# Paged attention with two layers on one core: squares moved between engines, page requests re-split, and several small steps re-ordered

**Profiler page.** How to read it: one execution, slowest core, us unless ns; L and a number is a source line. 1 busy time by engine, 2 the same in 40 slices (tenths; PEclk the granted TensorE clock), 3 DMA queues, 4 the chain that set the end, 5 groups by cost and what they waited for, 6 DMA issues and landing times. The chain is left out here.

```text
span 1526.9 us, 33847 instructions
## 1 busy us (share of the span) xinstructions
PE 1257.1 (82%) x8000; PEld 1101.2 (72%) x8000; DVE 809.5 (53%) x2012; ACT 762.4 (50%) x2188; POOL 951.1 (62%) x1136
## 2 busy tenths in 40 slices
PE   3478888888689888888877888888869898888889
PEld 3367777777568777777666777777767787777787
DVE  5365545556545555554646554545555555545544
ACT  3265455455445545554545555445545555555541
POOL 4456666676657666675756666666767676776700
PEclk8789999999999999999989999999999999999999
DMA  8876777777766777776767677776677666666621
GB/s 280 254 200 196 209 204 208 207 209 205 214 172 185 211 204 201 214 196 183 221 183 204 194 210 209 209 202 198 196 217 209 190 173 191 186 189 198 201 72 55
DMA packets 393826, 300.04 MB, mean 197 GB/s; under 512 B 45970, under 2 KB 349362, under 8 KB 393524
## 3 DMA queue, kind: packets, MB, share of 16 engines
q1 hardware_dynamic: 294564, 195.48, 44.0%
q0 software_dynamic: 24576, 67.14, 15.4%
q10 hardware_dynamic: 74544, 35.88, 8.3%
HBM read 271.28 MB, written 29.14 MB: 197 GB/s over the span
## 5 line engine op out<-in xcount | busy, mean ns | idle before, releaser
L1321 POOL DMA_INDIRECT v_rows<-in_kv,step_idx x512 | 539.1, 1053 | 170.2 <-issue 136.7
L871 ACT ACTIVATE soft<-soft,min_all 128x544 f32<-128x544 f32 x256 | 191.2, 747 | 400.3 <-DVE min_all L1083 222.7
L621 PE MATMUL O<-pT,v_rows 128*128 128x128 f32 x2048 | 287.6, 285 | 82.1 <-ACT pT L858 52.0
L621 PEld LDWEIGHTS O<-pT,v_rows 128*128 128x128 f32 x2048 | 266.9, 196 | 116.7 <-ACT pT L858 70.1
L199 PE MATMUL SX<-kT,qT_hi 128*128 128x288 f32 (+1 forms) x1024 | 231.2, 315 | 84.1 <-ACT kT L845 45.1
L1083 DVE CUSTOM_DVE_ANT_0 soft<-SX,mask 128x544 f32<-128x544 f32 x256 | 184.4, 720 | 188.9 <-remote 130.2
L199 PEld LDWEIGHTS SX<-kT,qT_hi 128*128 128x128 f32 x1024 | 166.1, 194 | 105.7 <-issue 74.7
L1341 POOL TENSOR_TENSOR rstd<-meansq,minus_half 128x4 f32<-128x4 f32 (+1 forms) x96 | 95.2, 992 | 205.2 <-DVE meansq L1071 204.3
L1090 DVE TENSOR_TENSOR soft<-soft,rden 128x544 f32<-128x544 f32 x256 | 212.5, 830 | 8.8
L1099 DVE TENSOR_TENSOR oT_lo<-O,oT_hi 128x128 fp32r<-128x128 f32 x256 | 74.0, 289 | 262.7 <-ACT oT_hi L865 215.0
L858 ACT ACTIVATE pT<-PT 128x640 f32<-128x640 f32 x256 | 178.3, 696 | 63.1 <-remote 38.1
(11 more groups left out here) (231 smaller groups left out, 2171.8 us busy)
## 6 DMA issues: line engine op xcount, KB each, us to landing
kT<-kT_pages SPq DMA_DIRECT2D x1536, 64.0 KB
kT<-kT_pages ACTq DMA_DIRECT2D x512, 64.0 KB
mask<-mask_rows SPq DMA_DIRECT2D x64, 272.0 KB
kT_pages<-stage SPq DMA_DIRECT2D x24, 512.0 KB
stage<-in_wqkv SPq DMA_DIRECT2D x22, 512.0 KB
x_raw<-in_xT SPq DMA_DIRECT2D x32, 256.0 KB
v_rows<-in_kv,step_idx POOLq DMA_INDIRECT x512
stage<-in_wo SPq DMA_DIRECT2D x16, 512.0 KB
```

What stands on the lines that cost most here:

```text
L621: nc.tensor.matmul(O[:, 0:P], v_rows[:, b, c, h * D:(h + 1) * D], pT[:, c * P:(c + 1) * P], start=c == 0, stop=False)
L871: nc.scalar.activation(probs[:, p % 2, 0:KEYS], scores[:, p % 2, :], ACT.Exp, bias=min_all[:, p:p + 1], scale=-1.0, accum_out=den[:, p:p + ...
L1321: G.indirect_dma_start(v_rows[:, b, c, :], None, v_half[:, :], bass.IndirectOffsetOnAxis(ap=step_idx[:, b * LC + c:b * LC + c + 1], axis=0 ...
```

**Timings so far.**

| what | before |
|---|---|
| time, median of 3 runs | 1518.09 us (1515.87 to 1526.91) |
| profiled execution, its own time and its span | 1528.75 us, 1526.9 us |
| granted TensorE clock over the span | 0.968 |
| TensorE matmul, weight load busy | 1257.1 us (82%), 1101.2 us (72%) |
| VectorE busy | 809.5 us (53%) |
| ScalarE busy | 762.4 us (50%) |
| GpSimd busy | 951.1 us (62%) |
| moved by DMA | 300.04 MB, mean 197 GB/s |
| SyncE page requests, ScalarE page requests | 1536, 512, of 64.0 KB |
| SyncE's wait for the finished y tile | 82.1 us in all, 24 times |

**Computes.**

```python
def _L0_cond_ref(x, Wq, Wk, Wv, Wo, q_norm_w, k_norm_w, k_cache, v_cache, block_table, cache_seqlens):
    q = jnp.einsum('bsd,ed->bse', x, Wq).reshape(bsz, seqlen, HQ, D)      # k and v in the same way
    q = _rmsnorm(q, q_norm_w)          # t * rsqrt(mean(t * t) + EPS) * w
    k = _rmsnorm(k, k_norm_w)
    pos = cache_seqlens[:, None] + jnp.arange(seqlen)[None, :]
    q = _rope(q, pos)
    k = _rope(k, pos)
    kc = k_cache[block_table].reshape(bsz, L, HK, D)                      # L = 16 pages x 32
    vc = v_cache[block_table].reshape(bsz, L, HK, D)
    k_all = jnp.concatenate([kc, k], axis=1)
    v_all = jnp.concatenate([vc, v], axis=1)
    ...
    scores = jnp.einsum('bqhd,bkhd->bhqk', q, k_all) * SCALE
    scores = jnp.where(valid[:, None, None, :], scores, -1e+30)
    probs = jax.nn.softmax(scores, axis=-1)
    o = jnp.einsum('bhqk,bkhd->bqhd', probs, v_all)
    return jnp.einsum('bse,de->bsd', o.reshape(bsz, seqlen, HQ * D), Wo)

x = x + _L0_cond_ref(...)
x = x + _L1_cond_ref(...)              # dense layer, two of eight experts of rank 16
```

**Modification.**

1. The squares of a projected block, and their sums, are made on VectorE (`tensor_tensor_reduce`) instead of ScalarE (`activation` with Square).
2. Of each row's 16 pages SyncE requests 13 and ScalarE 3 (12 and 4 before); ScalarE's requests stand at other pairs.
3. The copy of the new keys into the key tile (`fill_slots(i + 1, 0)`) stands ahead of the query copy and the exponential at pair 5.
4. The output of the seventh pair is rounded by ScalarE ahead of the exponential; the splits of the units stand one or two pairs later.
5. The cached rows that a unit is made of are requested right after the store of the unit before, not at the start of the tile.
6. The division of the probabilities is a `tensor_scalar` instead of a `tensor_tensor` with a broadcast operand.
7. At the start, weights and page lists are requested and stored ahead of the last four unit stores; some VectorE steps change place.

```diff
--- before.py
+++ after.py
@@ -70,7 +70,7 @@
     UNIT_PAGES = PAGES // UNITS
     UNIT_TILES = range(1, 1 + UNITS // 2)
-    SP_PAGES = 12
+    SP_PAGES = 13
     ACT_PAGES = NPP - SP_PAGES
     PAGE_BYTES = D * 2 * GK * PSIZE * 4
@@ -229,8 +229,10 @@
         UNIT_AT = (2, 6)
+        t_turns = lambda t: not isinstance(t, int) or t in UNIT_TILES
         def unit_at(t, p):
-            if isinstance(t, int) or p not in UNIT_AT:
+            if isinstance(t, int) and t not in UNIT_TILES or p not in UNIT_AT:
                 return None
             return 2 * t - 2 + UNIT_AT.index(p)
@@ -240,9 +242,9 @@
             def group(g, final):
                 body(g, 0, final)
-                with eng.Fori(1, 1 + UNITS // 2) as t:
+                with eng.Fori(1, UNITS // 2) as t:
                     body(g, t, final)
-                for t in range(1 + UNITS // 2, TILES):
+                for t in range(UNITS // 2, TILES):
                     body(g, t, final)
@@ -374,9 +376,6 @@
             def load_kn(n, g, u, k):
-                if k == 0:
-                    sp.wait_ge(sm["w_lo_ready"], g * HALVES)
-                    sp.nop(nofuse=True)
                 sp.wait_ge(sm["ku_done"], n - 1)
                 sp.nop(nofuse=True)
@@ -408,17 +407,19 @@
             sp.wait_ge(sm["mask_made"], 1)
             sp.dma_start(mask_dram[:, :], y_tile.bitcast(BF16)[0:BATCH, 0:KEYS]).then_inc(sm["mask_stored"], 16)
-            for u in range(UNITS):
+            for u in range(4):
                 store_unit(u, 0, u, True)
+            for half in range(2):
+                sp.wait_ge(sm["w_lo_ready"], half + 1)
+                load_half(0, 4 + half)
             sp.wait_ge(sm["list_ready"], GROUPS)
             for half in range(2):
                 sp.dma_start(page_dram[half * 2 * TILES:(half + 1) * 2 * TILES, :].rearrange("(a t) n -> a (t n)", a=1),
                              lists[half]).then_inc(sm["list_stored"], 16)
+            for u in range(4, UNITS):
+                store_unit(u, 0, u, True)
             sp.wait_ge(sm["list_stored"], 32)
             load_list(0)
-            for half in range(2):
-                sp.wait_ge(sm["w_lo_ready"], half + 1)
-                load_half(0, 4 + half)
             sp.wait_ge(sm["mask_stored"], 16)
             for half in range(2):
@@ -428,6 +429,9 @@
                 if b % 2 == 0:
                     read_pages(0, b // 2)
+                if b == 2:
+                    sp.wait_ge(sm["pages_read"], 1)
+                    load_list(1)
                 for j in range(SP_PAGES):
                     fetch_page(sp, b, j, page[b % 2 * SP_PAGES + j])
@@ -436,8 +440,6 @@
                     next_half(0, 6)
                     next_half(0, 7)
-            sp.wait_ge(sm["pages_read"], 1)
-            load_list(1)
             sp.wait_ge(sm["y_init"], 16)
             sp.wait_ge(sm["trig"], 2 + ROWS)
@@ -448,7 +450,7 @@
                 gn, tn = next_tile(g, t)
                 ending = not final and fixed and t == TILES - 1
-                turning = not final and not fixed
+                turning = not final and t_turns(t)
                 n_unit = UNITS + g * UNITS
                 if not (final and fixed and t >= TILES - 2):
@@ -456,9 +458,6 @@
                 sp.dma_start(y_tile[:, :], y_rows[bass.ds(t, 1), :, :].rearrange("a p n -> p (a n)")
                              ).then_inc(sm["y_in"], 16)
-                if turning:
-                    for k in range(2):
-                        load_kn(n_unit + 2 * t - 2 + k, g + 1, 2 * t - 2 + k, k)
                 if ending:
                     sp.wait_ge(sm["ku_stored"], (g + 2) * 16 * UNITS)
@@ -475,13 +474,15 @@
                 if not last:
                     load_pages(i + 1, 1)
-                if turning:
-                    store_unit(n_unit + 2 * t - 2, g + 1, 2 * t - 2, False)
                 if ending:
                     next_half(g + 1, WO_FIRST)
...
                     read_pages(i + 1, 1)
                     load_pages(i + 1, 2)
+                if turning:
+                    store_unit(n_unit + 2 * t - 2, g + 1, 2 * t - 2, False)
+                    if not fixed:
+                        load_kn(n_unit + 2 * t, g + 1, 2 * t, 0)
                 if ending:
                     next_half(g + 1, WO_FIRST + 1)
@@ -511,6 +512,14 @@
                 if turning:
                     store_unit(n_unit + 2 * t - 1, g + 1, 2 * t - 1, False)
+                    if not fixed:
+                        load_kn(n_unit + 2 * t + 1, g + 1, 2 * t + 1, 1)
+                if not final and fixed and t == 0:
+                    sp.wait_ge(sm["w_lo_ready"], (g + 1) * HALVES)
+                    sp.nop(nofuse=True)
+                    for k in range(2):
+                        load_kn(n_unit + k, g + 1, k, k)
                 if not final and fixed and t == TILES - 2:
                     next_half(g + 1, 4)
@@ -810,15 +819,6 @@
                     nc.scalar.activation(raw[:, :], PROJ[:, :], ACT.Copy).then_inc(sm["raw_ready"], 1)
-            def square_block(i, k):
-                act.wait_ge(sm["raw_ready"], i * NBLK + k + 1)
-                act.wait_ge(sm["ms_ready"], i * NBLK + k)
-                n = GK if k == 0 else REP
-                for r in range(n):
-                    sq = nc.scalar.activation(squares[:, r * D:(r + 1) * D], raw[:, r * D:(r + 1) * D], ACT.Square,
-                                              accum_out=sumsq[:, k, r:r + 1])
-                sq.then_inc(sm["sq_ready"], 1)
             def keep_v(i):
@@ -914,10 +914,8 @@
             nc.scalar.activation(warm[:, :], half_pi[:, 0:1], ACT.Exp).then_inc(sm["warm"], 1)
             take_block(0, 0)
-            square_block(0, 0)
             startup_block(2, 48, lambda half: stage[:, half, :, :])
             take_block(0, 1)
-            square_block(0, 1)
             take_kT_new(0)
             fill_slots(0, 0)
@@ -925,7 +923,6 @@
             take_qT(0, 0)
             take_block(0, 2)
-            square_block(0, 2)
             for b in range(1, ROWS):
                 load_pages(b, 0, ACT_PAGES)
@@ -940,40 +937,47 @@
                 ending = isinstance(t, int) and t == TILES - 1
+                FETCH_AT = {0: (0, 0, 2), 1: (0, 2, 1), 2: (1, 0, 2), 3: (1, 2, 1), 4: (2, 0, 3), 7: (3, 0, 3)}
                 def next_pages(p):
                     if p == 0:
...
                             act.nop(nofuse=True)
                         read_pages(i + 1)
-                    if p % GK == 0:
-                        act.wait_ge(sm["s_done"], i * PAIRS + p + GK)
+                    b, first, n = FETCH_AT[p]
+                    if first == 0:
+                        act.wait_ge(sm["s_done"], i * PAIRS + b * GK + GK)
                         act.nop(nofuse=True)
-                    load_pages(p // GK, p % GK * (ACT_PAGES // GK), ACT_PAGES // GK)
+                    load_pages(b, first, n)
                 for p in range(PAIRS):
                     take_pT(i, p)
-                    if not last:
+                    if p == UNIT_AT[1] + 1 and unit_at(t, UNIT_AT[1]) is not None and not final:
+                        u = unit_at(t, UNIT_AT[1])
+                        take_unit(UNITS + g * UNITS + u, u, KT[:, :], False)
+                    if not last and p in FETCH_AT:
                         next_pages(p)
-                    if not last and p in (1, 3, 6):
-                        square_block(i + 1, (1, 3, 6).index(p))
                     if not last and p == 3:
                         take_kT_new(i + 1)
                     if not last and p == 5:
+                        fill_slots(i + 1, 0)
                         take_qT(i + 1, 0)
+                    if p == 6:
+                        take_o_hi(i, p)
                     if p + 2 < PAIRS:
                         exponent(i, p + 2)
...
                     if p == 1:
                         fill_slots(i, 1)
-                    if not last and p == 5:
-                        fill_slots(i + 1, 0)
                     if not last and p in (0, 2, 4):
                         take_block(i + 1, (0, 2, 4).index(p))
-                    take_o_hi(i, p)
-                    u = unit_at(t, p)
-                    if u is not None and not final:
+                    if p != 6:
+                        take_o_hi(i, p)
+                    if p == UNIT_AT[0] + 1 and unit_at(t, UNIT_AT[0]) is not None and not final:
+                        u = unit_at(t, UNIT_AT[0])
                         take_unit(UNITS + g * UNITS + u, u, KT[:, :], False)
                     if not last and p == PAIRS - 1:
@@ -1065,6 +1069,15 @@
                                 ).then_inc(sm["uv_ready"], 1)
+            def square_block(i, k):
+                dve.wait_ge(sm["raw_ready"], i * NBLK + k + 1)
+                n = GK if k == 0 else REP
+                for r in range(n):
+                    cols = slice(r * D, (r + 1) * D)
```

(26 more changed lines are left out.)

**Outcome.** The kernel now needs 3.1% more time.

The changed kernel takes 1569.54 us (median of 10 runs, 1562.72 to 1575.1) against 1521.79 us of the kernel before, measured beside it (10 runs, 1515.87 to 1528.44). The ratio is 1.0314, with a 95% interval from 1.0288 to 1.0341: it is slower by 3.1%. The forecast was 1482 us.

The account below looks back on a forecast made before the run. TensorE, busy 82%, was taken to set the end in the tile loop. Savings of 27, 10 and 13 us took 1518 to 1468; 14 us taken back for SyncE's requests gave 1482 us, range 1442 to 1516.

Parts of the forecast that it names:

- the price of that split: SyncE's queue: four more requests per tile add 2.0 to 2.8 us, against slack of 82.1 us, 2.6 us a tile.
- took back 14 us of the gain: Tiles without SyncE slack: ScalarE's page list comes later, partly repaid by earlier new-key requests; 14 us off the 50 us.
- The rival given 0.08: SyncE's round limits nearly every tile: 90 us, less 41 of slack and 31 of gain, 1536 us; slower, chance 0.08.
- The gain of 50 us from the compute parts: TensorE's waits for ScalarE in the tile loop: 27, 10 and 13 us less, from 1518 to 1468 us.
- the copy of the new keys into their slot: Filling the slot ahead of the exponential removes about 27 of TensorE's 45.1 us wait; the rest passes on.
- the relief of ScalarE: ScalarE sheds ten squares, 3.0 us, and four page requests per tile; about 13 of 52.0 us for turned probabilities won.
- The seventh pair's output, rounded ahead of the exponential: Rounding the seventh output sooner removes about 10 of TensorE's 25.2 us wait for the output's low half.
- the price of the squares on VectorE: VectorE pays about the same for the ten squares per tile as ScalarE, about 0.3 us each, 3.0 us.
- the direction of the division: VectorE's scaling of 544 columns falls from 0.830 to about 0.45 us, eight times a tile, 3.0 us.
- VectorE's busy time didn't stay even: VectorE's load was to stay even: the faster scaling gives back what the squares cost, 3.0 us a tile.

**Why the prediction was wrong.**

- **The main cause of the slowdown is the new split of the page requests, 13 on SyncE's queue and 3 on ScalarE's.** Given to the kernel before by itself it cost 53.8 us (1571.9 against 1518.06 us, ratio 1.0351); taken back in the changed kernel it returned 52.4 us (1517.15 us, ratio 1.0002). The changed kernel is 47.8 us slower than the one before. The rest of the change together is worth 0.0%, within 0.3%.
- **The failed step is the price of that split.** The forecast put 2.0 to 2.8 us a tile for four more requests on SyncE against its slack (its wait for the finished y tile, 82.1 us in all) and took back 14 us of the gain. It counted ScalarE's four fewer requests as relief, and ScalarE's read of the page list into registers at nothing. The runs showed two costs in its place, one on each side of the split.
- **The cost on ScalarE was left out.** Before its first page request of a tile, ScalarE reads its share of the page list into registers, and nothing behind that read starts until it is done. With 4 entries a row the read took 1.1 to 1.2 us (median of 32), with 3 entries 3.1 to 3.2, and with 5 entries 4.7. In the changed kernel this is 106.5 us, and 42.6 with the old split; in the kernel before it rose from 47.7 to 115.8 us by the new split alone. The copy of the first projected block (`v_next`) stands behind it, and TensorE waits for that copy:

| kernel | ScalarE's register reads, us | its waits for the list, us | TensorE's wait for `v_next`, us | time, us |
|---|---|---|---|---|
| before | 47.7 | 14.8 | 14.0 | 1518 |
| before, 13 pages | 115.8 | 30.4 | 52.3 | 1571.9 |
| changed (13 pages) | 106.5 | 17.2 | 40.7 | 1569.5 |
| changed, 12 pages | 42.6 | 4.1 | 1.9 | 1517.2 |
| changed, 11 pages | 158.6 | 0.0 | 53.8 | 1539.4 |
| changed, unit's first store early | 119.2 | 59.8 | 101.0 | 1584.6 |
| changed, 12 pages, store early | 36.3 | 70.2 | 55.7 | 1534.9 |

- **The cost on SyncE was averaged over tiles that aren't alike.** In the old kernel only 13.8 of the 82.1 us of slack stood in the 12 tiles that also turn and store cached keys for the next group ("units"); with 13 pages 1.1 us of it was left, and these tiles grew from 44.4 to 47.1 us. The 38.2 us of slack still unused stood in other tiles. In tiles 1 to 5 of the last group, which had slack, the changed kernel takes 41.3 us with 12 and with 13 pages. SyncE's round grew by more than requests: back to back they went out 0.49 us apart at best, 2.0 us for four, and its two register reads a tile took 1.9 instead of 1.5 us each (medians, changed kernel with 13 and with 12 pages).
- **Which side weighs more is not shown,** because no run changed one without the other. The lists' delay behind SyncE's requests is the smaller part: ScalarE waited only 13 us more for them with 13 pages than with 12 in the changed kernel, and 16 us more in the old one. Against ScalarE's register read as the whole cause speaks the changed kernel with 11 pages: its reads are the longest, 116 us above those with 12 pages, but it is only 22.3 us slower, and its unit tiles are 0.5 us longer, against 2.5 us with 13 pages. That points to SyncE's round as the larger part in the unit tiles, but SyncE was relieved in the same run, which may have given something back.
- **How both reach TensorE** is seen at one tile's start in the changed kernel. ScalarE was free at 769.4, SyncE asked for the list at 771.15, and ScalarE read it from 773.1 to 776.3 and made its first page request at 776.49. ScalarE was idle for 8.36 us, and TensorE was held for 6.27 us. The Trainium skill, "DMA: Bandwidth & Descriptors", section "Anatomy of one DMA — SWDGE (gpsimd) path", says that DMA engines don't wait on semaphores and that such a wait happens on the issuing sequencer before dispatch. This trace agrees for ScalarE's queue: its page requests, and the exponential behind them, stood until the list had landed and was read.
- **The rival given 0.08 came nearest, and not by its own working.** It let SyncE's round be the limit of nearly every tile, at 90 us, less half of the slack and 31 us of gain, for 1536 us. The uneven slack was there, but the last group's tiles didn't grow, no gain stood against the loss, and half of its mechanism, ScalarE's register read, was missing.
- **The gain of 50 us from the compute parts didn't come.** With 12 pages all other parts together leave the time where it was (1.0002, 0.9975 to 1.0029). One failed term is the copy of the new keys into their slot, put ahead of the exponential: the forecast took 27 of 45.1 us as won. The wait did fall, to 10.0 us in the changed kernel with 12 pages, but the wait for the turned probabilities rose from 52.0 to 98.3 us, so the two together went from 97.1 to 108.3 us. Both are waits of TensorE for ScalarE; what was taken from one was waited at the other.
- **Another failed term is the relief of ScalarE.** The forecast took 13 us from it. The squares and the new division alone in the old kernel cost 21.7 us (1542.89 against 1521.23 us, ratio 1.0128), although ScalarE was busy 87.5 us less. On VectorE the squares stand in line with the steps that TensorE waits for: its wait for GpSimd's rotated queries rose from 13.9 to 42.8 us. In the full change, where the third block's squares stand earlier, that wait is 1.0 us, so this part of the loss needn't be in it. If the parts add, the others (slot copy, new order, row requests, start) are worth about 20 us; they weren't run by themselves.
- **The seventh pair's output, rounded ahead of the exponential:** 10 of 25.2 us were forecast as won, and the wait for the output's low part rose to 37.5 us with 12 pages and 52.8 us with 13. With the unit's first store put back early it was 18.1 us (12 pages) and 15.4 us (13 pages): the growth comes from the last pair of the unit tiles, where ScalarE, ahead of the eighth output, waits for that store (50.9 us in 12 tiles with 12 pages). Yet the early store makes the kernel slower, by 15 us with 13 pages and 18 us with 12. With 12 pages the wait moved: 50.9 us for the store became 0.9, and 4.1 us for the lists became 70.2. So ScalarE came to the start of the next tile ahead of the list and stood there instead.
- **What was right:** the price of the squares on VectorE (76.4 us, against 95.0 us for the ones on ScalarE, in the busy column), and the direction of the division, sized somewhat too well: 0.586 us instead of about 0.45. So VectorE's busy time didn't stay even but rose by 22.4 us. The Trainium skill, "VectorE: DVE Perf Modes", section "Mode 2×_2P — use both read ports for one tensor", says that a float32 `tensor_scalar` between SBUF operands can run at twice the rate and a `tensor_tensor` cannot. The trace agrees in direction and not in size: the instruction went from 830 to 586 ns on average, a factor of 1.4, and a one-input copy of 512 columns takes 434 ns.
- **Left open:** whether 13 pages would be free if ScalarE read 4 entries a row and used 3, which would part the two costs, and whether SyncE's list request, put ahead of the last row's page requests, would take the waits for lists away. Neither was tried. Why a read of 3 or 5 entries a row takes longer than one of 4 is open, too.

**What to carry to other kernels.**

Moving one request from one queue to another changes more than the number of requests: look at everything that is cut to the same count, here the register read of the addresses. The summary of the profile counts such a read as no work, and it shows as idle time of the engine with the cause "issue"; ask for it by its tile or its line. Price an added step tile by tile, since slack in one kind of tile doesn't pay for another. When a wait of the busiest engine for a neighbour is removed, look at its next wait for the same neighbour before counting the gain: only the sum of the two tells. And moving work to the less busy engine pays only if it doesn't stand there ahead of a step that the busiest engine needs; busy shares of about 50% on both sides said nothing about that.

**What the runs showed of the hardware.**

- The register read of a page list took a time that doesn't follow the number of entries. On ScalarE, for four rows: 4 entries each 1.1 to 1.2 us, 3 entries 3.1 to 3.2 us, 5 entries 4.7 us (medians of 32; the same in the old and the changed kernel). On SyncE, for two rows: 12 entries each 1.5 to 1.6 us, 13 entries 1.9 to 2.1 us, 11 entries 2.3 us (medians of 64).
- With 11, 12 and 13 of 16 pages on SyncE's queue the ratios of the changed kernel to the kernel before were 1.0107, 1.0002 and 1.0314, with the same bytes moved. These prices hold requests and register reads together.
- The mean DMA rate moved with the pace of the kernel: 191 GB/s in the changed kernel, 197 in the one before, the DMA engines' share in the middle stretches 0.68 to 0.69 against 0.70 to 0.71.
- The mean granted clock was 0.968 before, 0.943 after and 0.956 in the changed kernel with 12 pages. It doesn't follow the time alone: with the squares and the division alone it was 0.970 at a span of 1539.2 us. From before to after TensorE's busy time rose by 25.0 us with the same 8000 matmuls, so part of the 48.4 us between the two profiled spans stands in longer matmuls and not in waits.
